# Attention and gated FFN on one core: the first rows, the first gate chunks and the first scores in another order

## The diff under test

Row tiles 0 and 2 of the first batch are normalized by ACT, 1 and 3 by DVE (before: 0 and 1 by ACT, 2 and 3 by DVE), and the statistics of tile 2 come after DVE's work on tile 1. The first gate and up weights have a semaphore each, and PE does the gate products of chunks 0 and 1 for the first half ahead of the up products of both. The sums of squares of the weights are added up inside chunk 2, between gate and up. DVE takes the second batch's statistics after the casts of q and k, no longer ahead of chunk 3. The first batch's scores are done as four hi·hi matmuls, which wait for the casts alone, and then eight with lo parts.

```diff
@@ sync
-            sp.wait_ge(gu_loaded[0], 32)
+            sp.wait_ge(first_gate_loaded, 16)
+            sp.wait_ge(first_up_loaded, 16)
@@ gpsimd
-            for k in range(2):
-                load_gate_up(k)
+            pool.dma_start(gate_w[:, :, 0:PF], gate_rows[:, :, 0:PF]).then_inc(first_gate_loaded, 16)
+            pool.dma_start(up_w[:, :, 0:PF], up_rows[:, :, 0:PF]).then_inc(first_up_loaded, 16)
+            load_gate_up(1)
@@ scalar
-            for t in range(HT):
-                first_apply(t)
+            first_apply(0)
             take_first_xn_hi(0)
+            first_apply(2)
             take_first_xn_hi(1)
@@ vector
                 first_newton(1, k)
-                if k == 2:
-                    first_stats(2)
             first_shift(0)
-            first_shift(1)
+            first_apply(1)
+            first_stats(2)
             first_stats(3)
...
+            first_newton(3, 5)
+            first_shift(2)
             dve.wait_ge(scales_loaded, 32)
             nc.vector.tensor_tensor(gu_scale[:], gate_s_sb[:], up_s_sb[:], ALU.mult).then_inc(gu_scale_made, 1)
-            first_apply(2)
-            first_newton(3, 5)
+            first_apply(3)
             nc.vector.tensor_scalar(tanh_scale[:], gate_s_sb[:], 0.5 / XN_SCALE, None,
                                     ALU.mult).then_inc(scales_made, 1)
-            first_apply(3)
...
-            layernorm_stats(1)
             gate_chunk(0, 3)
-            layernorm_variance(1)
             take_qkv_hi(0, 0)
             take_qkv_hi(0, 1)
+            layernorm_stats(1)
+            layernorm_variance(1)
             layernorm_newton(1)
             gate_chunk(0, 4)
@@ tensor, scores(b)
+                if b == 0:
+
+                    pe.wait_ge(qkv_hi_made, 2)
+                    for t in range(TT):
+                        nc.tensor.matmul(row_bank(t), qkv_hi[:, 0, bass.ts(t, P)], qkv_hi[:, 1, :], start=True,
+                                         stop=False)
+                    pe.wait_ge(qkv_lo_made, 2)
+                    for t in range(TT):
+                        cols = bass.ts(t, P)
+                        nc.tensor.matmul(row_bank(t), qkv_lo[:, 0, cols], qkv_hi[:, 1, :], start=False, stop=False)
+                        nc.tensor.matmul(row_bank(t), qkv_hi[:, 0, cols], qkv_lo[:, 1, :], start=False,
+                                         stop=True).then_inc(scores_full, 1)
+                    return
@@ tensor, gate_chunk(b, c), between its gate and its up products
+                if n == 2:
+                    norms_of_weights()
@@ tensor, the start
-            first_chunk_hi(0, 0)
-            first_chunk_hi(1, 0)
+            pe.wait_ge(first_gate_loaded, 16)
+            first_hi(gate_bank(0), gate_w, 0, 0)
+            first_hi(gate_bank(1), gate_w, 1, 0)
+            pe.wait_ge(first_up_loaded, 16)
+            first_hi(up_bank(0), up_w, 0, 0)
+            first_hi(up_bank(1), up_w, 1, 0)
...
-            first_chunk_hi(0, 1)
+            first_hi(gate_bank(0), gate_w, 0, 1)
+            first_hi(up_bank(0), up_w, 0, 1)
...
-            first_chunk_hi(1, 1)
+            first_hi(gate_bank(1), gate_w, 1, 1)
+            first_hi(up_bank(1), up_w, 1, 1)
             first_chunk_lo(1, 1)
-            pe.wait_ge(xlo_made, HC)
-            pe.wait_ge(squares_made, 4)
-            nc.tensor.matmul(NORM_BANK, ones[:], square_parts[:, 0:2], start=True, stop=False)
...
```

More of the change, by code:

```diff
@@ L155, in gated_attention_ffn @@
         xout_loaded = [sem(f"xout_loaded{t}") for t in range(TT)]
+        first_gate_loaded = sem("first_gate_loaded")
+        first_up_loaded = sem("first_up_loaded")
         gu_loaded = [sem(f"gu_loaded{k}") for k in range(WP)]
@@ L183, in gated_attention_ffn @@
         first_ln_step = [sem(f"first_ln_step{t}") for t in range(TT)]
-        first_shift_made = [sem(f"first_shift_made{t}") for t in range(HT)]
+        first_shift_made = [sem(f"first_shift_made{t}") for t in range(TT)]
         first_xn_made = [sem(f"first_xn_made{t}") for t in range(TT)]
@@ L1032, in project_o, with norms_of_weights @@
                     nc.tensor.matmul(wo_bank(t), oT_lo[:, rows], wo_hi[:], start=False, stop=True).then_inc(wo_full, 1)
+            def norms_of_weights():
+                pe.wait_ge(xlo_made, HC)
+                pe.wait_ge(squares_made, 4)
+                nc.tensor.matmul(NORM_BANK, ones[:], square_parts[:, 0:2], start=True, stop=False)
+                nc.tensor.matmul(NORM_BANK[:, 0:1], ones[:], square_parts[:, 3:4], start=False, stop=False)
+                nc.tensor.matmul(NORM_BANK[:, 0:1], ones[:], square_parts[:, 4:5], start=False,
+                                 stop=True).then_inc(norms_full, 1)
             def gate_chunk(b, c):
@@ L1067, in down_group, with first_hi @@
                     last.then_inc(down_full, 1)
-            def first_chunk_hi(c, h):
+            def first_hi(bank, w, c, h):
                 cols = bass.ts(h, HS)
[L1071 to L1076, removed]
+                for j in range(HC):
+                    pe.wait_ge(xhi_made, 2 * h + j // 2 + 1)
+                    nc.tensor.matmul(bank[:, cols], w[:, j, bass.ts(c, P)], xn_hi[:, 0, j, cols], start=(j == 0),
+                                     stop=False)
             def first_chunk_lo(c, h):
@@ L1108, in _ @@
             nc.tensor.matmul(GU_NORM_BANK, ones[:], square_parts[:, 2:3], start=True, stop=True).then_inc(gu_norm_full, 1)
-            first_chunk_hi(1, 1)
+            first_hi(gate_bank(1), gate_w, 1, 1)
+            first_hi(up_bank(1), up_w, 1, 1)
             first_chunk_lo(1, 1)
-            pe.wait_ge(xlo_made, HC)
-            pe.wait_ge(squares_made, 4)
-            nc.tensor.matmul(NORM_BANK, ones[:], square_parts[:, 0:2], start=True, stop=False)
-            nc.tensor.matmul(NORM_BANK[:, 0:1], ones[:], square_parts[:, 3:4], start=False, stop=False)
-            nc.tensor.matmul(NORM_BANK[:, 0:1], ones[:], square_parts[:, 4:5], start=False,
-                             stop=True).then_inc(norms_full, 1)
             gate_chunk(0, 2)
```

## The computation

```python
xn = (x - mean) / sqrt(var + 1e-5)                 # x: (4, 512, 512) f32, by rows
q, k, v = split(xn @ Wqkv + bqkv)                  # Wqkv: (512, 384), each (4, 512, 128)
s = softmax(q @ k.T / sqrt(128)) @ v @ Wo + bo
gate = xn @ (gate_t * gate_s[:, None]).T           # gate_t, up_t: (1792, 512), entries -1, 0, 1
up   = xn @ (up_t * up_s[:, None]).T
g = silu((silu(gate) * up) @ (down_t * down_s[:, None]).T)
out = x + s * g                                    # float32
```

## Baseline

| | before |
|---|---|
| median of 3 runs | 373.52 us (373.42 to 373.71) |
| the profiled execution | 373.51 us, its span 371.7 us |
| PE busy | 364.4 us, 98% of the span |
| DVE, ACT, POOL busy | 217.9, 137.8, 119.7 us |
| the chain that ended last | PE 91%, DVE 5%, ACT 1%, DMA 1% |

### One profiled run, no edit

One profiled execution on the slowest core, in us unless ns is written; L12 is line 12 of the kernel. 1 busy time (PEld: TensorE's weight loads), 2 busy tenths in 40 slices (PEclk: granted clock), 3 DMA queues, 4 the chain that ended last, 5 costly groups with the idle time before them and its releaser, 6 DMA issues.

```text
span 371.7 us, 5454 instructions
## 1 busy us (share of the span) xinstructions
PE 364.4 (98%) x2108; PEld 191.0 (51%) x2108; DVE 217.9 (59%) x455; ACT 137.8 (37%) x241; POOL 119.7 (32%) x113
## 2 busy tenths in 40 slices
PE   8998999999999999999999999999999999999996
PEld 7843464464474444644456444464447444444445
DVE  6679877756666654367647756233256665443336
ACT  3563564325116543243312744233211654334101
POOL 4056548837101234433600134433200123433100
PEclk9999999999999999999999999999999999999999
DMA  8999875950014444000013443000001440000011
GB/s 167 291 311 140 109 119 86 174 54 1 30 71 136 98 104 131 0 3 0 5 53 121 108 99 71 2 1 2 0 30 71 136 97 9 2 0 1 2 56 56
DMA packets 54585, 27.36 MB, mean 74 GB/s; under 512 B 39328, under 2 KB 48544, under 8 KB 54560
## 3 DMA queue, kind: packets, MB, share of 16 engines
q1 hardware_dynamic: 39504, 21.51, 21.5%
q0 software_dynamic: 14624, 5.51, 13.0%
q10 hardware_dynamic: 432, 0.02, 0.1%
HBM read 20.99 MB, written 4.19 MB: 68 GB/s over the span
## 4 chain that ended last, share of the span: by engine, by line
PE 91%; DVE 5%; ACT 1%; DMA 1%; issue 1%; POOL 1%; DVEq 0%; ACTq 0%
PE psum L942 53%; PE psum L1064 26%; PE psum L959 3%; PE psum L964 1%; PE psum L1012 1%; PE psum L1030 1%; PE psum L1029 1%; PE psum L1018 1%; PE psum L1032 1%; PE psum L1013 1%; DVE hidden L731 1%; PE psum L1075 1%; DMA x_both<-in_x 1%; DVE gate_act L725 1%; PE psum L1083 1%
## 5 line engine op out<-in xcount | busy, mean ns | idle before, releaser
L348 POOL TENSOR_TENSOR hid_lo<-hidden,hid_hi 128x512 f16<-128x512 f32 x56 | 65.5, 1170 | 208.7 <-ACT hid_hi L454 208.6
L1064 PE MATMUL psum<-down_w,hid_hi 128*128 128x512 f16 (+2 forms) x336 | 88.8, 308 | 0.0
L1064 PE MATMUL psum<-down_w,hid_lo 128*128 128x512 f16 (+2 forms) x336 | 88.4, 308 | 0.0
L942 PE MATMUL psum<-xn_hi,up_w 128*128 128x512 f16 x216 | 81.9, 379 | 0.0
L942 PE MATMUL psum<-xn_lo,up_w 128*128 128x512 f16 x216 | 81.9, 379 | 0.0
L942 PE MATMUL psum<-xn_lo,gate_w 128*128 128x512 f16 x216 | 81.9, 379 | 0.0
L942 PE MATMUL psum<-xn_hi,gate_w 128*128 128x512 f16 x216 | 81.9, 379 | 0.0
L454 ACT ACTIVATE hid_hi<-hidden 128x512 f16<-128x512 f32 x56 | 35.2, 629 | 96.6 <-DVE hidden L731 96.6
L725 DVE SCALAR_TENSOR_TENSOR gate_act<-gate_act,psum 128x512 f32<-128x512 f32 x56 | 38.4, 686 | 51.0 <-ACT gate_act L449 50.9
L731 DVE SCALAR_TENSOR_TENSOR hidden<-gate_act,hid_scale,psum 128x512 f32<-128x512 f32 x56 | 41.9, 748 | 10.5 <-PE psum L942 9.3
L449 ACT ACTIVATE gate_act<-psum,tanh_scale 128x512 f32<-128x512 f32 x56 | 38.1, 681 | 22.4 <-PE psum L942 21.6
(11 more groups left out here) (128 smaller groups left out, 405.2 us busy)
## 6 DMA issues: line engine op xcount, KB each, us to landing
x_both<-in_x SPq DMA_DIRECT2D x16, 256.0 KB, 3.9
x_out<-in_x SPq DMA_DIRECT2D x16, 256.0 KB, 3.8
out<-x_out SPq DMA_DIRECT2D x12, 256.0 KB, 2.0
gate_w<-in_gate_t POOLq DMA_DIRECT2D x7, 256.0 KB, 4.7
up_w<-in_up_t POOLq DMA_DIRECT2D x7, 256.0 KB, 5.2
down_w<-in_down_t POOLq DMA_DIRECT2D x4, 448.0 KB, 9.1
wqkv_sb<-in_wqkv SPq DMA_DIRECT2D x2, 384.0 KB, 4.8
out<-x_out SPq DMA_DIRECT2D x4, 128.0 KB, 1.7
```

The source lines that it names most:

```text
L348: nc.gpsimd.tensor_tensor(hid_lo[:, c, :], hidden[:, c % 2, :], hid_hi[:, c, :], ALU.subtract).then_inc(lo_made, 1)
L942: last = nc.tensor.matmul(out, stationary, moving, start=(n == 0), stop=(n == len(terms) - 1))
L1064: last = nc.tensor.matmul(down_bank(n, lo, hi), half[:, c, bass.ts(t, P)], down_w[:, c, lo:hi], start=(c == 0 and half is hid_hi), stop=(c ...
```

## Timing with the edit

Change in run time: -0.18%.

The changed kernel took 372.91 us (median of 17 runs, 372.31 to 373.96); the kernel before, in as many runs on the same chip, 373.52 us. The ratio is 0.9982 with an interval of 0.9976 to 0.9989: faster by 0.18%, about 0.6 us. The profiled execution, at 372.71 us a little faster than the median, has a span of 370.9 us (371.7 before). PE lines have new numbers: L942 became L945 and the output projection's L1032 is L1048.

What follows compares the result with a forecast made beforehand. PE was taken to bound the kernel: 0.55 + 0.23 + 1.56 = 2.3 us possible, only about 1.1 to 1.7 us kept before a wait at the output projection; likeliest 1.3 us less, 372.2 us, range 371.4 to 373.0.

Steps and rivals of the forecast that it cites:

- it could gain 2.3 us there: PE's first 37 us: 0.55 at the start, 0.23 for the squares and 1.56 at the scores, together 2.3 us.
- the scores: First batch's scores on PE: the whole 1.56 us wait for the lo parts of q and k goes.
- At the start: First normalized rows on PE: first shift some 0.5 us earlier, transposes right after the warm-up; 0.55 us gained.
- The squares: PE's wait for the sums of squares of the weights: no longer waited for, 0.23 us gained.
- 0.88 us of room at the output projection: Output projection: rest of o ready at 65.19 us, read by PE at 66.07, which limits what PE keeps.
- The chain moves 0.2 to 0.8 us earlier: DVE, ACT and POOL from chunk 4 through softmax to the split of o: moves by only 0.2 to 0.8 us.
- the 1.3 us of the sum: Whole kernel: the likeliest gain, 1.3 us less, giving 372.2 us.
- the 1.1 to 1.7 us that the forecast allowed: PE's possible gain, about 1.1 to 1.7 us, before it waits at the output projection.
- A new wait of about 1 us at the output projection: Output projection: PE, arriving earlier, was expected to wait about 1 us there.
- The other side: Statistics collide with POOL's subtractions, chunk 4 on DVE comes 1 us later: 373.7 us; no own chance given (slower 0.04).

## Afterwards

### Why the prediction was right in direction and range, and where it was off

The main cause, as measured: PE does reach the first scores 2.4 us earlier (37.05 to 34.68 us), but the kernel gains only 0.6 us, because a chain of work on DVE, ACT and POOL stays where it was, and PE runs into its end. The chain leads from DVE's products of chunk 4 through softmax to the split of the first batch's o, the attention output, into its hi part and its rest (its last piece starts at 64.50 us before, 64.60 after). When DVE's statistics of the second batch, which now stand just ahead of that chain, were shortened from 2.46 to 0.59 us by reading 64 of 512 columns, with order and waits as they were, the time came to 371.6 us. The chain moves as one piece; from the profiles of the kernel before and five others:

| kernel | chunk 4 on DVE starts | rest of o starts | PE's first matmul on it | span |
|---|---|---|---|---|
| before | 38.38 | 64.50 | 66.07 | 371.7 |
| the change | 38.50 | 64.60 | 65.35 | 370.9 |
| statistics on 64 columns | 37.45 | 63.58 | 64.37 | 369.8 |
| statistics moved alone | 39.29 | 65.41 | 66.16 | 371.5 |
| change, statistics put back | 37.95 | 64.07 | 64.82 | 370.1 |
| change, subtraction behind the casts | 37.36 | 63.47 | 64.22 | 369.6 |

In all six the rest of o starts 26.1 us after chunk 4. PE had 1.57 us from there to its first use before; in the five others it has 0.75 to 0.79 us, of which 0.69 us are the making of the tile: it comes as soon as the tile is ready, or nearly so.

Point by point:

- *PE bounds the kernel, and only its first 37 us can shrink; it could gain 2.3 us there.* Right in the sum: 2.37 us by the start of the scores. Its terms were off in both directions and made up for each other, which is luck. At the start 0.55 us were forecast and 0.25 came (first transposes 8.47 to 8.22 us), because the warm-up, whose end the forecast took as fixed at 7.8 us, ran 0.6 us longer in this execution. Where a changed kernel's warm-up ended at 7.75 us, with POOL's subtraction held back, the transposes began at 7.97 us, 0.50 us earlier than before. The squares and the scores gave more than their listed waits of 0.23 and 1.56 us: by the distance between the starts of matmuls around them, 0.38 and 1.73 us.
- *Not all is kept, for DVE's chain has only 0.88 us of room at the output projection.* Right, and it is the cause. With a chain that is 0.10 us later the same sum gives 0.78 us; the span of the profiled execution shows 0.8, the medians 0.6.
- *The chain moves 0.2 to 0.8 us earlier.* This is the step that failed, and with it the 1.3 us of the sum, of which less than half came; the time lies 0.1 us inside the range. The chain moved 0.1 us later, though DVE's work ahead of it began 0.27 us earlier. The forecast had DVE's casts of q and k to fp16 end about 33 us (its own terms then add up to 38.0 for chunk 4, where it says 38.1); they ended near 33.5, because the cast of k was held up while POOL subtracted for q. What follows the casts was sized rightly: 4.96 us forecast, 5.04 measured. With POOL's subtraction put behind both casts they took 1.21 instead of 2.17 us, the chain came 0.9 us earlier beyond an earlier start, and the kernel took 372.13 us, 1.5 us less than the kernel before, inside the 1.1 to 1.7 us that the forecast allowed.
- *A new wait of about 1 us at the output projection.* Its size was near, its place was not: 1.08 us are lost ahead of probabilities times v, where PE needs v's lo part from POOL, made in the same chain, and only 0.48 us at the output projection (1.20 to 0.72 us of lead). Before, that lo part was ready at 58.23 us and read at 59.60, so its room was 1.37 us, also less than PE's gain.
- *The other side: statistics and POOL's subtractions collide and take everything back.* The statistics did not slow down beside POOL (2.46 us before, 2.46 us after); the cast did. With the statistics moved alone chunk 4 on DVE did come 0.9 us late, and the time was 373.45 us beside 373.6: what this rival described, reached through the cast.

So the parts do not add up. Moving the statistics alone gained nothing that could be measured (ratio 1.0001, 0.9992 to 1.001), the other parts without it gave 372.1 us, and with it 372.91: here the move costs about 0.75 us by the ratios, though it takes a wait of 1.06 us at the scores off PE. The start, the squares and the scores by parts carry the gain together; how it divides between them was not tried.

Before the change DVE lost time beside POOL too, in another place. From its timeline and POOL's:

```profile
34.62 2.38 POOL L338 TENSOR_TENSOR qkv_lo<-wqkv_sb,qkv_hi 128x512 f16<-128x512 f32 x2 [0.36 <-DVE qkv_hi L682]
```

```profile
34.80 1.11 DVE L611 TENSOR_TENSOR rs_t<-rs_y 128x4 f32<-128x4 f32 x1
35.94 1.08 DVE L614 SCALAR_TENSOR_TENSOR rs_u<-rs_t,var_eps 128x4 f32<-128x4 f32 x1
...
37.24 0.16 DVE L611 TENSOR_TENSOR rs_t<-rs_y 128x4 f32<-128x4 f32 x1
```

POOL began these subtractions only when both casts were nearly done (33.63 + 1.25 = 34.88 us), and two small Newton steps of the second batch's normalization, 0.16 us each when repeated, took 2.2 us beside them. With the statistics moved these steps take 0.16 us each, but the casts come when POOL is free to start between them. So what that move saved in these steps it paid in part at the cast of k, and it put the statistics into the chain besides. That POOL stretched the Newton steps is read from the rows; no run tried it alone.

On the cast: the Trainium skill, page "SBUF — State Buffer", section "Who interferes with whom", says that DVE and GpSimd share a pair of SBUF ports, that a cast can enter a mode that takes this pair, and that whoever comes second then stands still until the other is done. The traces agree in the main: with the statistics moved alone the cast of k began at 33.17 us beside a POOL subtraction of 32.90 to 34.06 us and ended at 34.33 us, 0.27 us after it, and took 1.16 us where the cast of q took 0.43.

### What to carry to other kernels

When one engine is busy all the time, a wait taken off it is worth only as much as the later meeting points have room: follow the other engines' chain forward from the place of the change, and read the room at every tile that the busy engine takes from it. The smallest room bounds the gain (0.88 us here, at the output projection), and the first that is too small shows where the new wait will stand (1.37 us, at probabilities times v). Work moved out of the way of one wait lands ahead of what comes after; ask which of the two is longer, and whether that work can stand where its engine is idle. A cast on DVE that comes just after GpSimd has started on the tile cast before it can lose most of the time of GpSimd's instruction (0.96 us beside one of 1.15 here); an order in which both casts come first cost nothing here.

### What the hardware showed unexpectedly

The warm-up, the same 22 fp32 matmuls (44 records) in every kernel, begins at 1.14 us in all profiled executions and took 6.65 us before, 7.25 us after the change, 7.93 us with the short statistics and 6.61 us with the subtraction behind both casts: its end moves by up to 1.3 us without any change to it. The view of windows shows the pace (stretch, length, PE busy and its records, granted clock, DMA share, GB/s), first of before, then of the changed kernel:

```profile
2.00:3.00 1.00, 1.00 (x6) 1.00 0.72 244
4.50:5.00 0.50, 0.50 (x7) 1.00 0.99 334
6.00:7.00 1.00, 1.00 (x12) 1.00 0.76 60
```

```profile
2.00:3.00 1.00, 1.00 (x6) 1.00 0.92 293
4.50:5.00 0.50, 0.50 (x4) 1.00 1.01 335
6.00:7.00 1.00, 1.00 (x12) 1.00 0.63 36
```

Both go at 6 records a microsecond at first and at 12 later, but in the half microsecond from 4.5 us the one has 7 and the other 4: after the change the pace doubled later. The granted clock in the rows is 1.00, the level of 2.4 GHz, throughout. The kernel before waited 0.68 us for the first rows behind its warm-up. The changed start passes such a delay on: after warm-ups of 7.10 us (statistics put back), 7.25 us (the change) and 7.93 us (short statistics) the first transposes began at 8.08, 8.22 and 8.90 us. The changed kernel's runs spread from 372.31 to 373.96 us and those of the kernel before from 373.15 to 374.51, so whether this widens the spread is open.

The Trainium skill, page "TensorE: Matmul & The Clock Gate", section "Part 1: The HAM clock gate (the "warmup" mystery)", says that the clock rises from 1.2 to 2.4 GHz at a point that varies from run to run; the doubled pace agrees with it, the granted clock in the rows does not show it.
